# A fused attention and FFN kernel: the last two head groups by query chunk, the FFN over 180 steps, transposes ahead of each FFN half, split first loads, another order at the end

## What was changed

Groups 2 and 3 (the last eight heads) are now worked off together by query chunk: chunk 0 of all four pairs, then chunk 1, and so on, and the last chunk in blocks that hold two pairs and 256 queries. So the rows of chunk 0 are whole at step 320, those of chunk 1 at 384, of chunk 2 at 448. The projections stand at other steps: steps 13 to 256 hold those of groups 0 and 1 and, of group 2, the keys, the values and one query chunk of each pair; 256 to 304 the keys, the values and two query chunks of group 3 (18 jobs in 48 steps); the other query chunks stand at 304 to 332 and between the FFN tiles. The FFN of tiles 0 to 13 stands at steps 333 to 516, with the transposes of tile t+1 ahead of each half of tile t, spread over one to three steps. The cast of the FFN weights is denser (every 12 steps), and the buffers of the end lie elsewhere, since xT is used longer. The first chunk of xT is loaded in four pieces, with the first K and Q jobs going by these pieces side by side; one small exponential is done at the start; the first Q job is evicted by VectorE. At the end the layer norm and the FFN of the last four tiles are in another order. The arithmetic stays as it is.

```diff
-SPLIT = 30
+SPLIT = 28
 def block_of(b):
-    return b // 8, (b % 8) // 2, b % 2
+    if b < 16:
+        return b // 8, (b % 8) // 2, b % 2
+    if b < SPLIT:
+        return 2 + b % 4 // 2, (b - 16) // 4, b % 2
+    return 2 + b % 2, 3, (b - SPLIT) // 2
+def q_block(p, c):
+    return 8 * (p // 2) + 2 * c + p % 2 if p < 4 else 16 + 4 * c + p - 4
...
+for _lo in range(0, 8, 2):
+    for _job in (("K", 0, 0), ("Q", 0, 0)):
+        if _lo == 0:
+            JIDX[_job] = len(JOBS)
+            JOBS.append(_job)
+            JEND[JIDX[_job]] = -1
+        FILL.setdefault(-1, []).append((JIDX[_job], _lo, _lo + 2))
...
 FIRST = len(JOBS)
 _run = [("Q", _p, _c) for _c in (2, 3) for _p in (0, 1)]
-for _g in range(1, 4):
+for _g in (1, 2):
     _run += [("K", 2 * _g, _c) for _c in range(4)] + [("Q", 2 * _g, 0)] + [("V", _g, _i) for _i in range(8)]
     _run += [("K", 2 * _g + 1, _c) for _c in range(4)] + [("Q", 2 * _g + 1, 0)]
-    _run += [("Q", _p, _c) for _c in range(1, 4) for _p in (2 * _g, 2 * _g + 1)]
-place_run(_run, 13, 428)
-LAST_QKV = len(JOBS) - 1
+    if _g == 1:
+        _run += [("Q", _p, _c) for _c in range(1, 4) for _p in (2, 3)]
+place_run(_run, 13, 256)
+_run = [("K", 6, _c) for _c in range(4)] + [("Q", 6, 0)] + [("V", 3, _i) for _i in range(8)]
+_run += [("K", 7, _c) for _c in range(4)] + [("Q", 7, 0)]
+place_run(_run, 256, 304)
+place_run([("Q", _p, 1) for _p in range(4, 8)], 304, 332)
...
-for _t, _n in ((0, 418), (2, 424), (4, 450), (6, 456), (8, 481), (10, 484), (12, 498)):
-    layernorm1((_t, _t + 1), _n, _n + 3, _n + 4)
-transpose(0, 432)
-transpose(1, 434)
-_n = 436
-for _t in range(6):
-    place_run([("F", _t, 0), ("F", _t, 1)], _n, _n + 8)
-    _n += 8
-    transpose(_t + 2, _n - 1)
-place_run([("F", 6, 0), ("F", 6, 1)], 484, 490)
-transpose(8, 490)
-place_run([("F", 7, 0), ("F", 7, 1)], 490, 495)
-transpose(9, 495)
-for _t, _n in ((8, 495), (9, 500), (10, 504)):
-    place_run([("F", _t, 0), ("F", _t, 1)], _n, _n + (5 if _t == 8 else 4))
-    transpose(_t + 2, _n + (5 if _t == 8 else 4))
-place_run([("F", 11, 0), ("F", 11, 1)], 508, 512)
-transpose(13, 512)
-place(("F", 12, 0), 512, 513)
-place(("F", 12, 1), 514, 515)
-place(("F", 13, 0), 515, 516)
-place(("F", 13, 1), 516, 517)
+for _t, _n in ((0, 322), (2, 330), (4, 386), (6, 396), (8, 450), (10, 458), (12, 482)):
+    layernorm1((_t, _t + 1), _n, _n + 4, _n + 5)
+def tile(t, n, a, b):
+    for half in range(2):
+        place(("T", t + 1, half), n, n + a)
+        place(("F", t, half), n + a, n + a + b)
+        n += a + b
+place(("T", 0, 0), 333, 335)
+place(("T", 0, 1), 335, 337)
+tile(0, 337, 2, 4)
+place(("Q", 4, 2), 349, 353)
+tile(1, 353, 2, 4)
+place(("Q", 5, 2), 365, 369)
+tile(2, 369, 2, 4)
+for _k, _q in enumerate((("Q", 6, 2), ("Q", 7, 2), ("Q", 4, 3), ("Q", 5, 3))):
+    place(_q, 381 + 4 * _k, 385 + 4 * _k)
+tile(3, 398, 2, 4)
+tile(4, 410, 3, 4)
+tile(5, 424, 3, 4)
+tile(6, 438, 3, 4)
+place(("Q", 6, 3), 452, 456)
+place(("Q", 7, 3), 456, 460)
+tile(7, 462, 2, 3)
+tile(8, 472, 2, 3)
+tile(9, 482, 2, 3)
+tile(10, 492, 1, 3)
+tile(11, 500, 1, 2)
+tile(12, 506, 1, 2)
+place(("F", 13, 0), 512, 513)
+place(("F", 13, 1), 515, 516)
 for _t in range(12):
     _n = JEND[JIDX["F", _t, 1]]
-    second(_t, _n + 1, _n + 3, _n + 4)
-second(12, 517, 518, 519)
-second(13, 518, 519, 520)
+    second(_t, _n + 1, _n + 4, _n + 5)
+second(12, 512, 514, 515)
+second(13, 517, 518, 519)
 TAIL = 14
+layernorm1((14, 15), 514, 515, 517)
 for _t in (14, 15):
-    layernorm1((_t,), 514, 515, 516)
+    at(YQ, 516, _t)
     transpose(_t, 518)
 for _k, _t in enumerate((14, 15)):
     for _c2 in range(2):
         place(("F", _t, _c2), 519 + _k, 520 + _k)
-    second(_t, 521 + _k, 522 + _k, 523 + _k)
+    second(_t, 519 + _k, 520 + _k, 521 + _k)
...
     kind = JOBS[j][0]
-    return (j < FIRST and kind in "KQ") or (kind == "T" and JOBS[j][1] >= TAIL and JOBS[j][2] == 1)
+    return (j < FIRST and kind in "KQ" and j != 1) or (kind == "T" and JOBS[j][1] >= TAIL and JOBS[j][2] == 1)
...
-QUANT_AT = {70 + 20 * q: q for q in range(NQ)}
+QUANT_AT = {60 + 12 * q: q for q in range(NQ)}
...
-    return 24 + 2 * (t // 4) + 1 if t < 12 else 30 + (t - 12) // 2
-def q_read(g, hp, c):
-    return 16 * (8 * g + 2 * c + hp + 1)
+    return 19 + 4 * (t // 4) if t < 12 else 29 + 2 * ((t - 12) // 2)
...
-    qT = sb("qT", (128, 2, S), BF16)
+    qT = sb("qT", (128, 8, 512), BF16)
...
-    wq = sb("wq", (128, 2, NC, 128), BF16)
+    wq = sb("wq", (128, 4, NC, 128), BF16)
...
-    bf_s = sb("bf_s", (128, D), offset=xT_at)
-    zf = sb("zf", (128, 4, D), offset=xT_at + 4096)
-    yq8 = sb("yq8", (128, 2, D), F8, offset=xT_at + 20480)
-    yqT = sb("yqT", (128, 2, NC, 128), BF16, offset=xT_at + 22528)
+    zf = sb("zf", (128, 4, D), offset=xT_at)
+    bf_s = sb("bf_s", (128, D), offset=wv_at)
+    yqT = sb("yqT", (128, 2, NC, 128), BF16, offset=wst_at)
+    yq8 = sb("yq8", (128, 2, D), F8, offset=wst_at + 4096)
...
-            e.wait_ge(ld_wk[0], 16)
+            e.wait_ge(ld_x0[0], 16)
             e.dma_start(out=tab[:, 0], in_=tab_h[:, 0]).then_inc(ld_tab[0], 16)
-            e.wait_ge(ld_wq[0], 16)
+            e.wait_ge(ld_x0[3], 16)
...
-            e.wait_ge(job_mm, LAST_QKV + 1)
+            e.wait_ge(job_mm, JIDX["V", 3, 7] + 1)
...
-            e.dma_start(out=xT[:, 0, 0:4], in_=xt_h[0, :, 0:4]).then_inc(ld_x[0], 16)
-            e.dma_start(out=xT[:, 0, 4:8], in_=xt_h[0, :, 4:8]).then_inc(ld_x0b, 16)
+            e.dma_start(out=xT[:, 0, 0:2], in_=xt_h[0, :, 0:2]).then_inc(ld_x0[0], 16)
             e.dma_start(out=wq[:, 0], in_=wq_h[0]).then_inc(ld_wq[0], 16)
+            for k in range(1, 4):
+                e.dma_start(out=xT[:, 0, 2 * k:2 * k + 2], in_=xt_h[0, :, 2 * k:2 * k + 2]).then_inc(ld_x0[k], 16)
...
+                if p >= 4:
+                    e.wait_ge(job_mm, JIDX["Q", p - 4, 3] + 1)
+                e.dma_start(out=wq[:, p % 4], in_=wq_h[p]).then_inc(ld_wq[p % 4], 16)
...
+            e.wait_ge(wq_dve, 6 * NQ)
             for gi, ts in enumerate(GROUPS):
                 for i in ts:
-                    e.wait_ge(y_ok, i + 1)
+                    e.wait_ge(y_ok, i + 1 if i < TAIL else NT)
...
-                        if c == 0 and cc == 4:
-                            e.wait_ge(ld_x0b, 16)
-                        i = e.matmul(ps, w[:, p % 2, cc, :], xT[:, c, cc, :],
+                        if j == 0 and cc % 2 == 0:
+                            e.wait_ge(ld_x0[cc // 2], 16)
+                        i = e.matmul(ps, w[:, cc, :], xT[:, c, cc, :],
...
-                if kt % 2 == 0 and b % 8 == 0:
+                if kt % 2 == 0 and b in (0, 8, 16, 18):
...
+            e.wait_ge(warm_ok, 1)
+            e.activation(lnv[:, 0:1], lnv[:, 0:1], AF.Exp, bias=0.0, scale=1.0)
...
-                        e.wait_ge(sc_done, q_read(g - 1, p % 2, c))
-                    dst = qT[:, p % 2, c * 512:(c + 1) * 512]
+                        e.wait_ge(sc_done, 16 * (q_block(p, c) - 7))
+                    dst = qT[:, q_block(p, c) % 8, :]
...
-                    e.wait_ge(job_mm, JIDX["T", i - 2, 1] + 1)
-                    e.tensor_scalar(yq8[:, i % 2, :], xr[:, i, :], mv[:, s, 0:1], rstd[:, s:s + 1],
-                                    ALU.subtract, ALU.mult, saturate=False).then_inc(yq_dve, 1)
                     e.wait_ge(yq_dve, i - TAIL + 1)
                 e.tensor_scalar(xr[:, i, :], xr[:, i, :], mv[:, s, 0:1], rstd[:, s:s + 1],
                                 ALU.subtract, ALU.mult).then_inc(y_ok, 1)
+            def last_fp8(i):
+                s = i % 4
+                e.wait_ge(rs1, 2 * (GROUP_OF[i] + 1))
+                e.wait_ge(job_mm, JIDX["T", i - 2, 1] + 1)
+                e.tensor_scalar(yq8[:, i % 2, :], xr[:, i, :], mv[:, s, 0:1], rstd[:, s:s + 1],
+                                ALU.subtract, ALU.mult, saturate=False).then_inc(yq_dve, 1)
```

More of the change, by code:

```diff
@@ L72, in place_run @@
                 JEND[j] = n
-for _n, _jobs in ((-1, [("K", 0, 0), ("Q", 0, 0)]), (0, [("V", 0, 0), ("V", 0, 1)]), (1, [("K", 1, 0)]),
+for _lo in range(0, 8, 2):
[5 more added lines that the diff above has]
+        FILL.setdefault(-1, []).append((JIDX[_job], _lo, _lo + 2))
+for _n, _jobs in ((0, [("V", 0, 0), ("V", 0, 1)]), (1, [("K", 1, 0)]),
                   (2, [("Q", 1, 0), ("K", 0, 1)]), (3, [("V", 0, 2), ("V", 0, 3)]), (4, [("K", 1, 1)]),
@@ L83 @@
 _run = [("Q", _p, _c) for _c in (2, 3) for _p in (0, 1)]
-for _g in range(1, 4):
+for _g in (1, 2):
     _run += [("K", 2 * _g, _c) for _c in range(4)] + [("Q", 2 * _g, 0)] + [("V", _g, _i) for _i in range(8)]
     _run += [("K", 2 * _g + 1, _c) for _c in range(4)] + [("Q", 2 * _g + 1, 0)]
-    _run += [("Q", _p, _c) for _c in range(1, 4) for _p in (2 * _g, 2 * _g + 1)]
-place_run(_run, 13, 428)
-LAST_QKV = len(JOBS) - 1
+    if _g == 1:
[5 more added lines that the diff above has]
+place_run([("Q", _p, 1) for _p in range(4, 8)], 304, 332)
 GROUPS = []
-BN1, Y1, BN2, OUT, RS1, RS2 = {}, {}, {}, {}, {}, {}
```

(59 more changed lines are left out.)

## The computation

```python
# x: (8, 2048, 1024) f32; H = 16 heads of HD = 64; one batch element per core
xq = rope(x @ wq.T + bq); xk = rope(x @ wk.T + bk); xv = x @ wv.T + bv     # by heads
scores = einsum('bhqd,bhkd->bhqk', xq, xk) / sqrt(64)
attn = softmax(scores); out = einsum('bhqk,bhkd->bhqd', attn, xv)
x = layernorm(x + out)                                   # over the 1024 columns
q8 = lambda t: clip(t, -448, 448).astype(float8_e4m3fn)
x = layernorm(x + (q8(x) @ q8(w_ffn).T + bias))
```

## Baseline

| | us |
|---|---|
| median of the timed runs (lowest, highest) | 687.93 (687.07, 737.81) |
| the profiled execution's own time | 686.47 |
| its span on the slowest core (core 0) | 684.6 |
| spans of the other cores | 676.5 to 684.4 |
| PE busy (TensorE matmuls) | 589.8 (86%) |
| ACT busy (ScalarE) | 534.0 (78%) |
| DVE busy (VectorE) | 365.1 (53%) |
| POOL busy (GpSimd) | 70.0 (10%) |

### Its profile

One profiled execution on the slowest core, in us unless ns is written; L12 is line 12 of the kernel. 1 busy time (PEld: TensorE's weight loads), 2 busy tenths in 40 slices (PEclk: granted clock), 3 DMA queues, 4 the chain that ended last, 5 costly groups with the idle time before them and its releaser, 6 DMA issues.

```text
span 684.6 us, 18607 instructions; the slowest of 8 cores (676.5 to 684.6 us)
## 1 busy us (share of the span) xinstructions
PE 589.8 (86%) x6508; PEld 338.5 (49%) x6592; DVE 365.1 (53%) x791; ACT 534.0 (78%) x593; POOL 70.0 (10%) x64
## 2 busy tenths in 40 slices
PE   2799999999988899999899999988878786787843
PEld 0365555665544456655455666544444443443411
DVE  0364555335556663336666532544764755855583
ACT  0346999999988899999899999987668687565523
POOL 4000000000000000000000000000170330433020
PEclk9999999999999999999999999999889999798976
DMA  8999621002101110011020000000000001001103
GB/s 135 175 232 341 120 47 17 18 18 48 34 1 33 32 33 17 18 33 33 17 45 20 18 2 2 2 1 2 1 33 33 32 32 62 33 32 63 63 32 123
DMA packets 10312, 34.80 MB, mean 51 GB/s; under 512 B 1520, under 2 KB 1648, under 8 KB 9328
## 3 DMA queue, kind: packets, MB, share of 16 engines
q0 software_dynamic: 4176, 18.88, 13.4%
q1 hardware_dynamic: 6048, 14.72, 6.3%
HBM read 35.69 MB, written 8.39 MB: 64 GB/s over the span
## 4 chain that ended last, share of the span: by engine, by line
PE 43%; ACT 29%; DVE 11%; issue 10%; DMA 4%; ACTq 1%; DVEq 1%; another core or an unknown queue 1%; POOL 0%; SPq 0%; POOLq 0%
ACT PT L537 29%; PE ps_sc L480 10%; PE ps_pv L509 10%; PE ps_j L463 8%; PE ps_j L435 7%; PE ps_j L444 6%; DMA bv_s<-bvrep 2%; DMA wq<-wqg 2%; DVE on_s L645 1%; PE ps_sc L492 1%; DVE bn L682 1%; DVE bn L683 1%; DVE zf L606 1%; DVE yqT L599 1%; DVE raw L581 1%
## 5 line engine op out<-in xcount | busy, mean ns | idle before, releaser
L537 ACT ACTIVATE PT<-ps_sc 128x1024 bf16<-128x1024 f32 x512 | 497.9, 1022 | 83.2 <-PE ps_sc L480 49.7
L509 PEld LDWEIGHTS ps_pv<-va,PT 128*128 128x128 bf16 x4096 | 192.5, 99 | 84.9 <-issue 24.6
L509 PE MATMUL ps_pv<-va,PT 128*128 128x65 bf16 x4096 | 208.0, 195 | 14.7 <-DVE on_s L645 9.8
L480 PE MATMUL ps_sc<-qT,kT 64*128 64x512 bf16 x960 | 189.5, 391 | 14.1 <-ACT PT L537 10.6
L463 PE MATMUL ps_j<-wfq,yqT 128*128 128x512 bf16 x234 | 72.3, 420 | 18.1 <-DVE yqT L599 12.9
L435 PE MATMUL ps_j<-xT,wk 128*128 128x512 bf16 x224 | 71.7, 393 | 16.1 <-DMA xT<-xTc 12.1
L444 PE MATMUL ps_j<-wv,xT 128*128 128x256 bf16 x512 | 80.8, 279 | 0.0
L435 PE MATMUL ps_j<-xT,wq 128*128 128x512 bf16 x226 | 75.5, 397 | 1.7 <-issue 1.3
L480 PEld LDWEIGHTS ps_sc<-qT,kT 64*128 64x128 bf16 x960 | 46.8, 93 | 47.1 <-issue 23.0
L593 DVE TENSOR_TENSOR va<-ps_j,bv_s 128x512 bf16<-128x512 f32 x32 | 22.1, 693 | 75.8 <-PE ps_j L444 36.1
L444 PEld LDWEIGHTS ps_j<-wv,xT 128*128 128x128 bf16 x512 | 39.9, 99 | 34.0 <-issue 30.3
(11 more groups left out here) (55 smaller groups left out, 324.5 us busy)
## 6 DMA issues: line engine op xcount, KB each, us to landing
xr<-x POOLq DMA_DIRECT2D x4, 2048.0 KB, 55.4
out<-zf SPq DMA_DIRECT2D x16, 512.0 KB, 2.6
wst<-wfh SPq DMA_DIRECT2D x16, 256.0 KB, 2.7
xT<-xTc POOLq DMA_DIRECT2D x3, 1024.0 KB, 30.6
wk<-wkg POOLq DMA_DIRECT2D x8, 256.0 KB, 4.4
wq<-wqg POOLq DMA_DIRECT2D x8, 256.0 KB, 3.8
wv<-wvg POOLq DMA_DIRECT2D x4, 512.0 KB, 9.9
xT<-xTc POOLq DMA_DIRECT2D x2, 512.0 KB, 9.6
```

Of the source, the lines that this page charges most:

```text
L480: i = e.matmul(ps_sc[:, n % 2, half * 512:(half + 1) * 512], kT[r0:r0 + 64, g % 2, hp, kt * 128:(kt + 1) * 128], qT[r0:r0 + 64, hp, qc * 5 ...
L509: i = e.matmul(ps_pv[:, half, t * 65:t * 65 + 65], PT[:, n % 4, half * 512 + t * 128:half * 512 + (t + 1) * 128], va[:, g % 2, kt, h * 65: ...
L537: e.activation(PT[:, n % 4, :], ps_sc[:, n % 2, :], AF.Exp, bias=SHIFT, scale=0.125).then_inc(exp_done, 1)
```

## Expected

TensorE and ScalarE, both near their limits, were taken to bound the steps. Steps at 528 us against 552, an end 3 us shorter and at most 1 us at the start gave about 26 off 687.9: 662 us, range 650 to 675.

## Timing with the edit

Slower: a run takes 3.8% more time than it did.

| | before | after |
|---|---|---|
| median of the timed runs (lowest) | 687.5 us (687.1) | 713.4 us (713.0) |
| ratio, with its 95% interval | | 1.038 (1.036 to 1.040) |
| span of the slowest core | 684.6 us | 712.3 us |
| mean granted clock of that core | 0.957 | 0.933 |

What follows compares the result with a forecast made beforehand.

Steps and rivals of the forecast that it cites:

- steps 256 to 304: Dense projection steps, 0.375 jobs a step: 0.63 attention plus 0.72 projections is 1.35, with small losses 1.40 us, 67 us in all.
- steps 304 to 332: The stretch between the dense projections and the FFN steps, put at 29 us.
- the FFN stretch at 1.18 us a step: Steps 332 to 512: TensorE about 1.07 us, ScalarE 1.02 plus second layer norm and small operations, 1.18 a step, 213 us.
- Steps 45 to 256: Steps ahead of the dense projections, said to stay at 1.04 us each, 219 us.
- The rival: VectorE or bank waits stall both full engines; 180 steps at 1.35 us, 692 us; slower by over 2% had 0.03.
- The end: The 32.6 us end, said to get perhaps 3 us shorter as the last casts come earlier.
- the start: Kernel start, gaining at most a microsecond, as its chain is a 12.7 us bias load left behind the same loads.
- The 152 us that it divided by 82 steps: Kernel before, last 82 steps with nearly the whole FFN: 152 us, 1.85 us a step, neither engine full.

Runs made afterwards that it cites:

- run 8: Not a follow-up run: part of the phrase "run 8 us past the last exponential", where run is a verb and 8 us a time.

## Afterwards

### Why the prediction was wrong

**The main cause.** The changed kernel took 25.9 us more than the one before (713.4 against 687.5) because VectorE now delivers small results late that ScalarE and TensorE wait for. The casts of the FFN weights, 3.0 us of VectorE each, fell into the step ahead of a block's norm (the softmax division of its output), which must free the accumulator that TensorE writes next. And the small product that ScalarE's last pass of the second layer norm reads fell behind a rotary unit (VectorE's work on one K or Q projection) and a norm, while ScalarE was already asking for it. With only the casts moved by one step and ScalarE's pass three steps behind the product, all work kept, the kernel took 690.0 us, 0.25% above the kernel before. That is 23.4 of the 25.9 us: 8.7 for the casts alone (704.8 us), and 14.7 more for the pass. The kernel before already waited for this product, 6.6 us over steps 304 to 511 against 14.1; the later pass was not tried there, so some of the 14.7 us may be had in it as well.

**The forecast by steps was right where work sets the time.** For steps 256 to 304, with 18 projections in 48 steps, it gave 67 us from 0.63 us of attention and 0.72 us of projections a step, and 66.9 was measured. For steps 304 to 332 it gave 29, measured 28.8.

**The step that failed: the FFN stretch at 1.18 us a step.** The forecast took ScalarE's busy time a step, with the second norm in it, as the rate of steps 332 to 512: 213 us. Measured were 249.6 us for 332 to 511, 1.39 a step. The work itself was not put too low: over these steps ScalarE was busy for 1.09 us a step and TensorE, half clock included, for 1.16. What was missing is the order in which the engines ask one another. Over steps 304 to 511 ScalarE's waits for scores fell from 45.1 to 26.5 us, as the forecast wanted, but its waits for the product and for mean and variance rose from 9.6 to 28.0 us, and the longer ones were followed by TensorE at 1.2 GHz. With casts and pass moved, steps 332 to 511 took 231.3 us.

**The half clock had no price in the forecast.** Core 0 spent 68 us between steps 13 and 511 at half clock; before, it was 37.5 us. What that costs can be read where cores of one run differ. With casts and pass moved, steps 368 to 384 took 18.9 us on the three cores without a spell and 20.1 to 20.2 on the five that had one of 3.4 us. In the kernel before, steps 304 to 511 took 272.4 us on the core with 17 us at half clock and 279.4 on that with 37.5. Both give some 0.35 us for each us at half clock. By this estimate the 31 us more are worth about 11 of the 27.7 us that core 0 lost; the rest are the waits themselves and the denser projections.

**The casts were not in the sum.** Steps 45 to 256 were to stay at 1.04 us, 219 us in all. They took 231.5, and 222.4 with casts and pass moved. That casts stood one step ahead of a norm could be read from the diff: 96, 144, 192 and 240 are 60 plus multiples of 12, and multiples of 16, and a block's norm stands one step behind a multiple of 16. In the kernel before, none did.

**The rival named the mechanism, and still fell short.** The forecast's way to the other side said that with both engines near full each wait for VectorE would stall both, at 1.35 us a step over the FFN, and gave 692 us. The steps from 332 on ran at 1.39. It missed the 713.4 us by 21, mainly because it left steps 45 to 256 as they were, 12.5 us too low. A time more than 2% above the kernel before had 3 chances in 100. The list of cast steps, set beside the list of norms, would have given it more.

**The remaining terms.** The end was to get 3 us shorter and got 7.9; the start was to gain up to 1 us, and the exponentials began 3.0 us later on core 0 (0 to 3 us later on the others), which was not tried by itself. The dense projections cost 17.6 us more than the same steps before, as was forecast. The forecast's terms add up to 27 us off, where it wrote 26. The 152 us that it divided by 82 steps run 8 us past the last exponential, so these steps took nearer 1.75 us than 1.85.

**What stays open.** With the two placements mended the kernel is on a par with the one before, and still 28 us above the forecast. On core 0 the stretch from step 304 gives 19.1 us back and the end 6.4, against 17.6 for the dense projections and 10.5 for the start and the first 256 steps. Steps 332 to 511 are 20 us above what 1.18 a step gives. ScalarE still waits 18.2 us there for mean and variance, and TensorE stands 6.4, 5.8 and 2.7 us at steps 336, 402 and 462, and 3.1 us at step 303 for a rotary result; no run took these waits away with all work kept. Taking GpSimd's bias addition nearly out brought the changed kernel 10.3 us, but the kernel before 8.9 us as well; so the slow rotary products beside it are real (2.00 and 2.56 us for 0.42), and not the main cause of the difference.

### What to carry to other kernels

In a kernel that two engines fill almost wholly, the busy time of a step is a lower bound of its length. Before spreading work over such a kernel, write down for each step what the third engine has in its queue ahead of each small result that the full ones wait for. Let the waiting engine ask some steps later than the result is issued. Moving the small product and the pass that reads it together by two steps only moved the stall (713.4 to 712.7 us); moving the pass alone by three steps removed it. A run that leaves a cost out needs the same run on the kernel before, or it explains a difference with a cost that both have.

### What was not expected of the hardware

A wait of TensorE of 2.77 us, with two of 0.57 and 1.00 us in the three steps ahead of it, was followed by 5.5 us at a granted clock of 0.50. With the pass moved, the same 16 steps were 3.7 to 5.0 us shorter. The length of a single wait did not settle it: with casts and pass moved and all work kept, a wait of 1.43 us at step 447 was followed by 3.4 us at half clock on core 3 and by none on core 0. VectorE's bf16 products of two SBUF operands took 2.00 and 2.56 us instead of 0.42 while GpSimd added f32 tiles; on core 0 of the changed kernel four of the 128 products took 2.0 to 2.6 us and one 0.73, in the kernel before none was over 0.43.
